# Alternating stores and reloads, a third PSUM bank for swapped blocks, and a later second half of the totals in a group-normalised depthwise convolution

**Profile.** How to read it: one execution, slowest core, us unless ns; L and a number is a source line. 1 busy time by engine, 2 the same in 40 slices (tenths; PEclk the granted TensorE clock), 3 DMA queues, 4 the chain that set the end, 5 groups by cost and what they waited for, 6 DMA issues and landing times.

```text
span 2170.2 us, 74278 instructions
## 1 busy us (share of the span) xinstructions
PE 2121.3 (98%) x25696; PEld 1556.6 (72%) x25696; DVE 1875.1 (86%) x2731; ACT 1865.0 (86%) x3058; POOL 1495.1 (69%) x1285
## 2 busy tenths in 40 slices
PE   6999999999999999999999999999999999999997
PEld 4677777777777777777777777777777777777775
DVE  6888888888888888888888888888888888888886
ACT  5888888888888888888888888888888888889882
POOL 1667777677776677776777766777767777767775
PEclk9999999999999999999999999999999999999999
DMA  9799999999999999999999999999999999999996
GB/s 198 183 252 251 254 254 253 254 255 252 255 252 260 256 251 259 254 253 252 258 255 252 259 253 254 254 254 252 254 257 254 254 251 257 255 253 253 257 239 156
DMA packets 1114708, 538.51 MB, mean 248 GB/s; under 512 B 65968, under 2 KB 1114544, under 8 KB 1114576
## 3 DMA queue, kind: packets, MB, share of 16 engines
q1 hardware_dynamic: 1111040, 535.56, 99.1%
q10 hardware_dynamic: 3536, 1.79, 0.4%
HBM read 268.65 MB, written 268.44 MB: 247 GB/s over the span
## 4 chain that ended last, share of the span: by engine, by line
PE 72%; POOL 14%; issue 10%; ACT 1%; DVE 1%; DMA 1%; POOLq 0%; ACTq 0%; DVEq 0%
PE wide L220 53%; PE crossed L227 17%; POOL xt L447 12%; PE totals L284 2%; POOL bands L441 2%; DMA xt<-x_dram 1%; ACT u L385 0%; ACT unused L367 0%; POOLq L445 0%; DVE z L506 0%; PE wide L324 0%; DVE patches L489 0%; ACT unused L353 0%; ACTq L159 0%; DVE sums L538 0%
## 5 line engine op out<-in xcount | busy, mean ns | idle before, releaser
L220 PE MATMUL wide<-patches,bands 64*64 64x480 f32 x12288 | 1938.3, 572 | 4.4 <-DVE patches L489 2.8
L447 POOL TENSOR_TENSOR xt<-xt,z 128x532 f32<-128x532 f32 x1024 | 1337.6, 1323 | 639.9 <-DVE z L506 639.2
L220 PEld LDWEIGHTS wide<-patches,bands 64*64 64x64 f32 x12288 | 989.2, 132 | 229.2 <-issue 7.7
L227 PE MATMUL crossed<-patches,bands 64*64 64x128 f32 x12288 | 1005.6, 273 | 14.4 <-DVE z L506 1.7
L227 PEld LDWEIGHTS crossed<-patches,bands 64*64 64x64 f32 x12288 | 766.5, 132 | 310.0 <-issue 260.0
L497 DVE STREAM_TRANSPOSE z<-wide 128x960 f32<-128x960 f32 x512 | 605.7, 1183 | 200.7 <-PE wide L220 187.2
L489 DVE STREAM_TRANSPOSE patches<-u 128x1216 f32<-128x1216 f32 x512 | 718.4, 1403 | 1.3 <-ACT u L385 1.2
L367 ACT ACTIVATE unused<-xt,minus_mean 128x1024 f32<-128x1024 f32 x512 | 589.1, 1151 | 22.1
L385 ACT ACTIVATE u<-xt,shift,scale 128x1024 f32<-128x1024 f32 x512 | 594.2, 1233 | 4.4 <-DVE shift L478 3.8
L353 ACT ACTIVATE unused<-xt 128x1024 f32<-128x1024 f32 x504 | 535.4, 1062 | 23.8 <-DMA xt<-x_dram 6.3
L506 DVE STREAM_TRANSPOSE z<-crossed 64x256 f32<-64x256 f32 x1024 | 458.5, 448 | 38.9 <-PE crossed L227 2.7
(11 more groups left out here) (21 smaller groups left out, 126.3 us busy)
## 6 DMA issues: line engine op xcount, KB each, us to landing
xt<-x_dram SPq DMA_DIRECT2D x2040, 128.0 KB, 3.2
out_dram<-xt SPq DMA_DIRECT2D x2032, 128.0 KB, 2.7
out_dram<-xt SPq DMA_DIRECT2D x24, 64.0 KB, 1.9
xt<-x_dram ACTq DMA_DIRECT2D x8, 128.0 KB, 9.2
out_dram<-xt ACTq DMA_DIRECT2D x8, 64.0 KB, 2.1
xt<-taps_dram ACTq DMA_DIRECT2D x4, 48.0 KB
mask<-band_mask_dram ACTq DMA_DIRECT2D x1, 15.0 KB
```

The costliest lines, as they stand in the source:

```text
L220: return nc.tensor.matmul(wide[halves[half], (j * CG + c) % WIDES, 0:WIDE * BLK], weights(c, rows, shift, half), moving(j, c, rows, shift) ...
L227: return nc.tensor.matmul(crossed[halves[1 - half], (j * PAIRS + c // 2) % CROSSINGS, at:at + CROSSED * BLK], weights(c, rows, shift, half ...
L447: nc.gpsimd.tensor_tensor(result, result, z[:, c % ZR, :, 0:OUTW], ALU.add).then_inc(added, 1)
```

**Timings so far.**

| | before |
|---|---|
| median of 3 runs | 2180.32 us (2176.06 to 2182.14) |
| profiled execution, its own time | 2172.82 us |
| its span | 2170.2 us |
| busy: PE, DVE, ACT, POOL | 98%, 86%, 86%, 69% |
| DMA moved, mean rate | 538.51 MB, 248 GB/s |
| chain of waits by engine | PE 72%, POOL 14%, issue 10%, ACT 1%, DVE 1%, DMA 1% |

**Reference program.**

```python
# x: (16, 256, 128, 128) float32, weight: (256, 1, 3, 3)
def _gn(v, G=32, eps=1e-5):              # groups of 8 channels
    g = v.reshape(B_, G, C_ // G, H_, W_)
    m = jnp.mean(g, axis=(2, 3, 4), keepdims=True)
    s = jnp.var(g, axis=(2, 3, 4), keepdims=True)
    return ((g - m) / jnp.sqrt(s + eps)).reshape(v.shape)

kernel = buf.at[POS_IDX].set(tap).at[NEG_IDX].set(-tap)   # 8 taps, placed twice in a 5 x 5 kernel
x = x + conv_general_dilated(_gn(x), kernel, padding=2, feature_group_count=256)
```

**Patch.** Three edits. SyncE issues the stores of a quad one quadrant at a time, each followed by a quadrant's reload of the image two places earlier: with images 0 and 1 go the reloads of images 2 and 3 of the quad before, with images 2 and 3 those of images 0 and 1 of the same quad. "crossed" has three banks in turn where it had two, and the scratch tile `stat` moves from PSUM to SBUF for it. The second half of the totals stands behind the first wide matmul of channel 2, where it stood at the end of channel 1. The unrolling of two loops follows the number of banks.

```diff
-CROSSINGS = 2
+CROSSINGS = 3
...
+        stat = sb("stat", [P, 4, QB])
-        stat = ctx.enter_context(nc.psum_tensor("stat", [P, 512 // QB, QB], F32))
...
-            def reload(t, b):
-                if t + SLOTS < T:
-                    sp.wait_ge(stored[b], (t + 1) * 16 * QR)
-                    load(sp, t + SLOTS, b)
-            def store(t, b):
-                sp.wait_ge(added, (t + 1) * CG)
+            def store_and_reload(t, b):
+                n, of = (t, b - QB // 2) if b >= QB // 2 else (t - 1, b + QB // 2)
+                back = n >= 0 and n + SLOTS < T
+                if b == 0:
+                    sp.wait_ge(added, (t + 1) * CG)
+                if back:
+                    sp.wait_ge(stored[of], (n + 1) * 16 * QR)
+                    n += SLOTS
                 for q in QUADRANTS:
-                    sp.dma_start(out_q[t // QUADS, t % QUADS, b, q], image(t, b)[q * BLK:(q + 1) * BLK])\
+                    rows = slice(q * BLK, (q + 1) * BLK)
+                    sp.dma_start(out_q[t // QUADS, t % QUADS, b, q], image(t, b)[rows])\
                         .then_inc(stored[b], 16)
+                    if back:
+                        sp.dma_start(image(n, of)[rows], x_q[n // QUADS, n % QUADS, of, q])\
+                            .then_inc(loaded[n % SLOTS][of], 16)
...
             for t in range(T - 1):
-                store(t, 0)
-                store(t, 1)
-                store(t, 2)
-                reload(t, 0)
-                store(t, 3)
-                reload(t, 1)
-                reload(t, 2)
-                reload(t, 3)
+                for b in range(QB):
+                    store_and_reload(t, b)
...
                 if lead:
                     to_wide(j, c, lower, 0, 1, start=True)
+                if between is not None and c == EVENT + 1:
+                    between(upper)
...
-                if between is not None:
+                if between is not None and c == EVENT:
                     between(lower)
                 if lead:
-                    if c % 2 == 0 and not (isinstance(n, int) and n < 4):
-                        pe.wait_ge(z_made, n - 2)
+                    if c % 2 == 0 and not (isinstance(n, int) and n < 2 * CROSSINGS):
+                        pe.wait_ge(z_made, n - 2 * (CROSSINGS - 1))
...
                     to_crossed(*two, upper, 0, 1, stop=True).then_inc(crossed_made, 1)
-                if between is not None:
-                    between(upper)
```

More of the change, by code:

```diff
@@ L313, in quads @@
                     pe.nop(nofuse=True)
-                    channel(t * CG + c, j, c, statistics if c == EVENT and not last else None)
+                    channel(t * CG + c, j, c, statistics if not last else None)
             pe.wait_ge(consts_in, 16 * (QR + 1))
@@ L338, in _ @@
             pe.wait_ge(zeros_set, ZEROS)
-            in_steps(pe, quads, 2, 2, 2)
+            in_steps(pe, quads, 2, CROSSINGS, 3)
             for n in range(2):
@@ L498, in from_wide, with from_crossed @@
                     .then_inc(wide_kept, 1)
-            def from_crossed(t, p):
+            def from_crossed(t, j, p):
                 n = t * PAIRS + p
@@ L504, in from_crossed @@
                 for to, of in ((slice(0, HP), slice(HP, P)), (slice(HP, P), slice(0, HP))):
-                    made = crossed[of, p % CROSSINGS, 0:2 * CROSSED * BLK].rearrange("p (c n) -> p c n", c=2)
+                    made = crossed[of, (j * PAIRS + p) % CROSSINGS, 0:2 * CROSSED * BLK].rearrange("p (c n) -> p c n", c=2)
                     nc.vector.transpose(z[to, at:at + 2, WIDE:NBLK, :], made).then_inc(z_made, 1)
@@ L512, in quads @@
                     if p > 0 or not (isinstance(t, int) and t == 0):
-                        from_crossed(t - (p == 0), (p - 1) % PAIRS)
+                        from_crossed(t - (p == 0), j - (p == 0), (p - 1) % PAIRS)
                     if p == 0 and not last:
@@ L559, in _ @@
                 sum_of(2, b)
-            in_steps(dve, quads, 1, 2, 1)
-            from_crossed(T - 1, PAIRS - 1)
+            in_steps(dve, quads, 1, 2 * CROSSINGS, 1)
+            from_crossed(T - 1, T - 1, PAIRS - 1)
 def tap_selection():
```

**Forecast.** The prediction took ScalarE's cycle, 16.6 us a quad, as the limit. Reloads 0.6 us late, trimmed to 0.15 us net of the gain, cost some 19 us over 125 quads: 2197 us, range 2145 to 2255.

**Effect.** The kernel now needs 11.1% more time.

The change makes the kernel slower: 2421.75 us, median of five runs (2419.96 to 2424.92), against 2178.49 us (2176.06 to 2182.14), a ratio of 1.1115 (95% interval 1.1099 to 1.113). The profiled execution's span went from 2170.2 to 2418.1 us, by 247.9 us or 1.95 us for each of 127 quads.

What follows compares the result with a forecast made beforehand.

Steps and rivals of the forecast that it cites:

- the sum: The prediction's reckoning for the whole kernel: 0.15 us a quad lost, net of the gain, over 125 quads some 19 us.
- ScalarE's cycle is the limit, with TensorE's waits off it: ScalarE's work of about 15.0 us plus 1.57 us until TensorE's totals sets the pace: 16.6 us a quad.
- the third bank takes away TensorE's waits and TensorE then waits at the totals: TensorE's waits ahead of crossed matmuls, 260.0 us or 2.0 us a quad, go; TensorE waits for ScalarE at the totals instead.
- The gain of 0 to 0.15 us a quad: From the third bank at TensorE, with the second half of the totals one wide matmul later: 0 to 0.15 us.
- the alternating transfers cost, as reloads come too late: In SyncE's queue, reloads of images 2 and 3 wait for the next quad's addition: 0.6 us a quad late.
- taken its pace as given: For the DMA queue, lateness was reckoned at 6.26 us for twelve issues and 3.2 us to landing.
- Trimming for an emptier queue: An emptier DMA queue may land reloads sooner, so of 0.6 us a quad 0.15 us was counted, net of gain.

**Why the prediction was wrong.**

**The step that failed is one that the sum did not have: the move of the scratch tile `stat` from PSUM to SBUF.** It was treated as free room for the third bank. It is the main cause: with that one line changed alone, the kernel took 2434.07 us against 2180.98, 11.6% more. The four small VectorE operations that make scale and shift have had both inputs in SBUF since, and then each waits for the instruction that GpSimd is running: together 2.71 us a quad instead of 0.66. They run just when GpSimd adds, and ScalarE cannot normalise until they are done: its wait for shift rose from 3.8 to 224.7 us, of a loss of 247.9 us between the two profiled executions. Two runs show why: with one input of each in PSUM, other operands and results in SBUF, the kernel took 2182.05 us, as before; with `stat` in SBUF but GpSimd's additions beside these operations cut to a nineteenth, the wait for shift fell to 16.3 us.

The Trainium skill's page "SBUF — State Buffer", section "Who interferes with whom", states this: a VectorE instruction with two SBUF inputs contends with a GpSimd instruction that reads SBUF, one with at most one SBUF input, outside the modes that use two ports, does not, and whoever starts first keeps the shared port for its whole instruction. The traces agree: 945 and 1067 ns for the first two operations against 158 ns with one input each in SBUF, and ends 0.01 to 0.03 us after GpSimd's.

**That ScalarE's cycle is the limit, with TensorE's waits off it: right that it has no slack, but the queue of transfers has none either.** The prediction took 15 us of ScalarE's work and 1.6 us for the totals as a quad's time. What was added to that cycle, 1.77 us a quad, is nearly all of the 1.95 us by which the kernel lengthened. But when only the transfers alternated, the median store took 28 ns longer to issue and the median reload 12 ns, 0.64 us for a quad's 32 issues, and the kernel lengthened by 0.68 us a quad.

**That the third bank takes away TensorE's waits and TensorE then waits at the totals: right.** The waits ahead of crossed fell from 260.0 to 64.8 us, and TensorE's wait at the totals for ScalarE's sum appeared with 86.0 us. The gain of 0 to 0.15 us a quad did not show: with `stat` back in PSUM, bank and later totals in, the kernel took 2269.02 us; with the alternating transfers alone, 2266.84. The slower queue covers a gain in both, and in the first the root also comes after the mean; the third bank and the later totals were not run by themselves, so whether they gain anything stays open.

**That the alternating transfers cost, as reloads come too late: right that they cost, but the term was too small and its reason mostly another.** The sum put the reloads 0.6 us a quad too late, since they wait for the next quad's addition, and trimmed this to 0.15 net. Alone, the alternating order cost 86 us, 0.68 us in each of 127 quads, with ScalarE's sums waiting 145.7 us for loads. But the queue itself went slower: SyncE needed 0.540 us an issue against 0.516, and stood only 10.1 of 1600 us for additions. The sum had taken its pace as given. In one run of the changed kernel with GpSimd's additions of two channels cut short, SyncE waited for no addition between 300 and 1900 us, SyncE's alternating issues were 85% of the chain that ended last, and the kernel still took 2258.22 us, 76 us more than before. So most of the cost points to the queue's pace, and little to the wait for an addition. Trimming for an emptier queue did not hold either: with the alternation alone SyncE issued nearly all the time, so the queue did not empty. (The sum itself, 2180.32 us and 19, makes 2199, where 2197 was stated.)

**In the changed kernel this second cost is covered.** Sums waited 6.1 us for loads, since ScalarE's cycle, longer by the wait for shift, leaves the transfers time; SyncE waited 241.4 us for additions. So the parts do not add up: 253 us for `stat` alone and 86 us for the transfers alone make 243 us together.

**What to carry to other kernels.**

Where a tile lies is part of its cost: before moving an operand from PSUM to SBUF, look at which VectorE operations then have two inputs in SBUF, and at what GpSimd runs beside them; with one input left in PSUM these cost nothing extra. A tiny operation in the cycle that sets the pace is to be priced by that wait, up to a whole GpSimd instruction, and not by its 0.17 us. When a repair gives back less than the loss, look for a second limit that the first had covered. And before a queue is called slow, look at its issuer's own waits: issues per microsecond alone only tell the kernel's pace again.

**What the hardware showed beyond what was expected.**

A VectorE operation that stands behind GpSimd is shown as a long busy operation, up to 1243 ns for 128x4 elements, with the usual small idle time before it; only GpSimd's ends beside it tell. The wait is paid anew for each operation: of a chain of four, the first two took 945 and 1067 ns on average, each behind a GpSimd instruction of its own, and where GpSimd went on with a band, all four waited.

Alternating the directions quadrant by quadrant throughout slowed the queue by over 4% (0.540 against 0.516 us for 128 KB, and 0.538 where SyncE never waited for an addition), though the DMA engines were less busy: their share for this queue was 99.1% in the kernel before and 85.1% in the full alternation. What in an issue takes longer was not found.
